# Eight groups of attention heads on eight cores: groups 2 to 7 laid out by DMAs, the weighing moved behind two transposed scores, one weight split moved behind an inverse root

## The chip, the cores and the metric

The kernel runs on all 8 cores of one Trainium2 chip. Each core takes 4 of the 32 batch rows; nothing is exchanged between cores. The metric is the device time of the slowest core in microseconds (us), as the median of several runs.

## The reference, cut to what matters

One gated cross-attention layer and one gated mixture of experts, both behind a layer norm without weights, on x of shape (32, 64, 256), in float32:

```python
x = x + tanh(g_xattn) * attn(layernorm(x), ctx)
x = x + tanh(g_ffn) * moe(layernorm(x))

def attn(x, c):                       # 64 channels, 8 heads of 8 channels, 256 positions
    q, k, v = proj(x, Wq), proj(c, Wk), proj(c, Wv)      # with biases
    q, k = rotary(q), rotary(k)
    p = softmax(q @ k.T / sqrt(8))                        # 256 x 256 for each row and head
    return proj(p @ v, Wo)

def moe(x):                           # 8 experts of 176 hidden units, the best 2 of a channel row
    w = top-2 softmax of x @ Wg.T
    return sum_e w[e] * ((silu(x @ W1[e].T) * (x @ W2[e].T)) @ W3[e].T)
```

## The kernel before, in words

**Tiles.** The 4 batch rows of a core are 2 pairs (2 x 64 channels fill the 128 partitions). A pair has 16 heads, cut into 4 groups of 4 heads; so there are 8 groups, 0 to 3 of pair 0 and 4 to 7 of pair 1. Four heads lie side by side in the 32-partition quarters of `qS` (queries) and `kM` (keys, one masked copy for each head). A float32 operand is held as a rounded part and a rest, whose products are stacked along the contraction, with one more row that takes the row maximum.

**A group's steps.** `score(n, h)` (line 374, 2 matmuls) for 4 heads h; VectorE takes each negative row maximum (`row_max`, line 850). `add_max(n)` (line 384) adds the maxima to the queries in PSUM, ScalarE copies them out (`copy_qm`, line 671), and `score_t(n, h)` (line 398, 2 matmuls) makes the transposed scores, of which ScalarE takes the exponential (`expo`, line 677). `weigh(n, s)` (line 413, 16 matmuls for a group) multiplies the exponentials by the values. For every two groups VectorE transposes, divides and transposes back (`normalise`, 4 steps, lines 858, 861, 865, 869). `project_out(p)` (line 421) follows for a pair, then the residual, the second layer norm (moments at line 881, inverse root on GpSimd, lines 1058 and 1060, scaling at line 885), `turn_x2` (a transposition on TensorE, line 427), a copy and a rest (lines 682 and 891), and the experts: `up` (line 435, 6 matmuls; the first one also gives the gate scores), `choose` and `route` (small VectorE operations on 1 to 8 columns, lines 897 to 921, that end in `wrow`), `tanh` (line 695), `glu_u` (line 925), `glu_v` (line 938), `turn_h` (line 472), `down` (line 482).

**How q and k get into their layout.** Groups 0 to 3 are stacked by selection matmuls (`stack_k` line 340, `stack_q` line 348) and copied to `kM` and `qS` by ScalarE and VectorE (`mask_k`, lines 664 and 840; `copy_q`, line 658). Groups 4 to 7 are laid out by DMAs from SyncE (`lay`, 4 for the keys at line 277, 1 for the queries at line 280), and TensorE then puts the queries into PSUM with one matmul (`place_q`, line 356).

**The order.** Each engine's order is written out by hand, and semaphores join them. All loads of the weights are issued by SyncE (lines 264 and 266), in one queue with the laying DMAs. The expert weights need splitting into a rounded part and a rest on GpSimd: 8 `split_up` (lines 1085 and 1087) and 4 `split_down` (lines 1092 and 1094), two instructions each. GpSimd's order near the middle is: 8 `split_up`, the inverse root of pair 0's second norm, 4 `split_down`, the inverse root of pair 1's. In the loop over groups TensorE issues (lines 555 to 572):

```python
for n in range(GPP, last):
    if n > GPP:
        score(n, 2)
    for s in range(TC):
        weigh(n - 2, s)
    ...
    score_t(n - 1, 0)
    place_q(n)
    score(n, 3)
    score_t(n - 1, 1)
    score(n + 1, 0)
    score_t(n - 1, 2)
    score(n + 1, 1)
    score_t(n - 1, 3)
```

Of the kernel before, what the change touches and what calls it, by code (L numbers as in the profile page):

```python
# [30 lines left out]
P = 128  # L31
PAIRS = B // 2
GH = 4
# [18 lines left out]
TERMS = 4  # L52
HP = GH // 2
# [49 lines left out]
def build(nc, x, ctx_in, w_proj, table_a, table_c, gates, w_o, w_up, w_down, out):  # L103
# [3 lines left out]
    with ExitStack() as stack:  # L107
# [19 lines left out]
        sel_r = sb("sel_r", [P, 4, GPP, P], F32R)  # L127
# [12 lines left out]
        kq_hi, kq_lo = (sb(n, [P, 2, T], F32R) for n in ("kq_hi", "kq_lo"))  # L140
        kq_terms = sb("kq_terms", [P, 2, TERMS, T], F32R)

# [38 lines left out]
        wp_in = [sem("wp_in0"), sem("wp_in1")]  # L181
# [14 lines left out]
        k_laid, q_laid = [sem(f"k_laid{g}") for g in range(GPP)], [sem(f"q_laid{g}") for g in range(GPP)]  # L196
# [19 lines left out]
        WARM_START, WARM_Q, WARM_FIRST = 6, 1, 1  # L216
        GATE = 12
        ROPE, ROPE_TERMS = 5, 6
        ONES_TERM = TERMS - 1

# [4 lines left out]
        def score_bank(n, h):  # L225

            if n < GPP:
                return s_bank[h % 2]
            return (s_bank[0], s_bank[1], stk_bank[1])[(GH * (n - GPP) + h) % 3]

        def q_bank(n):

            if n < GPP:
                return stk_bank[n % 2][:, 0:T]
            return stk_bank[0][:, 0:T]
# [14 lines left out]
        def _(sp):  # L250
            sp.dma_start(xt[:, 0, :], x_d[0]).then_inc(x_in[0], 16)
            sp.dma_start(wp[:, 0:2, :], w_proj[:, 0:2, :]).then_inc(wp_in[0], 16)
            sp.dma_start(tab[:], table_a).then_inc(tab_in, 16)
            sp.dma_start(xt[:, 1, :], x_d[1]).then_inc(x_in[1], 16)
            sp.dma_start(cst[:], table_c).then_inc(cst_in, 16)
# [12 lines left out]
            def lay(n):  # L268

                g, at = n - GPP, n % KBUF  # L270
                sp.wait_ge(scored_t, 4 * (n - KBUF) + 4)
                if g == 0:
                    sp.wait_ge(terms_set, 2)
                    sp.wait_ge(rope[1], ROPE_TERMS)
                for j in range(GH):
                    rows = slice(Q * g + KCH * j, Q * g + KCH * (j + 1))
                    sp.dma_start(kM[Q * j:Q * j + Q, at, j, :].bitcast(F32), kq_terms[rows, 0].bitcast(F32)).then_inc(k_laid[g], 16)
                if g == 0:
                    sp.wait_ge(rope[1], 2 * ROPE_TERMS)
                sp.dma_start(qS[:, at, :].bitcast(F32), kq_terms[Q * g:Q * g + Q, 1].bitcast(F32)).then_inc(q_laid[g], 16)  # L280
# [14 lines left out]
        def _(pe):  # L295
# [33 lines left out]
            def stack_k(n):  # L329
# [3 lines left out]
                if n == 1:  # L333
                    pe.wait_ge(k_masked, HP)
                if n >= 1:
                    pe.wait_ge(k_masked_v, HP * n)
                if n >= 2:
                    pe.wait_ge(qm_copied, n - 1)
                for part, src in enumerate((kq_hi, kq_lo)):
                    mm = pe.matmul(k_stack(n), sel_r[:, 2 + part, n, :], src[:, 0, :],  # L340
# [3 lines left out]
            def stack_q(n):  # L344

                for part, src in enumerate((kq_hi, kq_lo)):
                    pe.wait_ge(rope[0], 2 * ROPE - 2 + part)
                    mm = pe.matmul(stk_bank[n % 2][:, 0:T], sel_r[:, part, n, :], src[:, 1, :],
# [3 lines left out]
            def place_q(n):  # L352

                pe.wait_ge(q_laid[n - GPP], 16)
                pe.wait_ge(qm_copied, n if n > GPP else n - 1)
                pe.matmul(q_bank(n), ident_r[:], qS[:, n % KBUF, :], start=True, stop=True, skip_group_check=True)

            def score(n, h):

                if n < GPP:  # L360
                    pe.wait_ge((k_masked, k_masked_v)[h // HP], HP * n + h % HP + 1)
                if h == 0 and n < GPP:
                    pe.wait_ge(q_copied, n + 1)
                if h == 0 and n >= GPP:
                    pe.wait_ge(k_laid[n - GPP], 16 * GH)
                    pe.wait_ge(q_laid[n - GPP], 16)
                if n >= GPP and (n - GPP) * GH + h == 2:
                    pe.wait_ge(qm_copied, GPP)
                elif n >= GPP and (n - GPP) * GH + h >= 3:
# [8 lines left out]
            def add_max(n):  # L378
# [4 lines left out]
                for t in range(TC):  # L383
                    mm = pe.matmul(q_bank(n)[:, t * P:(t + 1) * P], mpl[:, n // GPP, n % 2, t, :], ident_r[:],
# [17 lines left out]
            def weigh(n, s):  # L402
# [12 lines left out]
                if s == TC - 1:  # L415
                    mm.then_inc(pv_done, 1)

# [90 lines left out]
            for r in range(2):  # L508
                project_q(1, st_bank[0], r)
            score(1, 0)  # L510
# [6 lines left out]
            stack_k(2)  # L517
            stack_q(2)
# [8 lines left out]
            score(2, 2)  # L527
            score_t(1, 0)
            stack_k(3)
            stack_q(3)  # L530
            score(2, 3)
            score_t(1, 1)
            for s in range(TC):
                weigh(0, s)
            score_t(1, 2)
            score(3, 0)
            score_t(1, 3)
            add_max(2)

            score(3, 1)  # L540
            score_t(2, 0)
            score(3, 2)
            score(3, 3)
            score_t(2, 1)
            for s in range(TC):
                weigh(1, s)
            score_t(2, 2)
            score(4, 0)
            score_t(2, 3)
            score(4, 1)  # L550
            add_max(3)
# [3 lines left out]
            for n in range(GPP, last):  # L555
                if n > GPP:
                    score(n, 2)
                for s in range(TC):
# [632 lines left out]
```

## Time and profile before

| what | value |
|---|---|
| median of 3 runs | 87.69 us (87.18 to 87.94) |
| the profiled execution | 86.56 us |
| its span, slowest core (core 0) | 84.8 us (the cores: 83.3 to 84.8) |
| outside the span | 1.76 us |
| busy on core 0: TensorE | 72.2 us, 85% |
| VectorE | 65.8 us, 78% |
| ScalarE | 44.0 us, 52% |
| GpSimd | 46.8 us, 55% |

The span runs from the first to the last instruction of a core. Busy shares are means over stages with different limits. All times below are us from the start of the span, of core 0 where nothing else is said. Matmuls are pipelined, so that two rows of TensorE can overlap.

### The profile page before, as it was taken

What the parts mean: (1) busy time and instruction counts of PE and PEld (TensorE: products, weight loads), DVE (VectorE), ACT (ScalarE), POOL (GpSimd) and SP (SyncE); (2) the same over time, 40 slices, a digit from 0 to 9 for tenths busy, and PEclk for the clock granted to TensorE, in tenths of its full rate; (3) what the DMA queues carried; (4) which work ended last, traced back from release to release, by engine and by line L of the source; (5) the groups of instructions that cost most, each with busy time, mean ns of one, the idle gap of its engine ahead of it and who ended that gap; (6) DMA issues with size and microseconds to landing.
All of it is one profiled execution on the core that took longest, in us unless ns stands there. A gap on an engine that the chain in (4) does not pass through costs nothing.

```text
span 84.8 us, 1585 instructions; the slowest of 8 cores (83.3 to 84.8 us)
## 1 busy us (share of the span) xinstructions
PE 72.2 (85%) x524; PEld 57.4 (68%) x525; DVE 65.8 (78%) x148; ACT 44.0 (52%) x93; POOL 46.8 (55%) x59
## 2 busy tenths in 40 slices
PE   4867768919899989998997899965999999999970
PEld 1135636718767657675864769551999999999960
DVE  5738999998988799979759897999874878478430
ACT  0996897947897565756665709302035042044200
POOL 7980517999999999999928999920210000000000
PEclk9999999999999999999999999998589999999999
DMA  0998999700037565657700000000000000001001
GB/s 11 272 161 251 302 286 310 286 16 0 3 51 120 180 115 184 117 177 119 298 9 0 0 8 0 0 0 0 0 0 0 0 0 0 0 8 62 0 0 62
DMA packets 4679, 7.22 MB, mean 85 GB/s; under 512 B 832, under 2 KB 2880, under 8 KB 4672
## 3 DMA queue, kind: packets, MB, share of 16 engines
q1 hardware_dynamic: 4240, 6.67, 28.7%
q10 hardware_dynamic: 432, 0.46, 2.1%
q8 instruction: 4, 0.07, 0.3%
q14 instruction: 3, 0.02, 0.1%
HBM read 5.82 MB, written 0.26 MB: 72 GB/s over the span
## 4 chain that ended last, share of the span: by engine, by line
PE 56%; DVE 24%; DMA 7%; ACT 4%; issue 4%; SPq 1%; DVEq 0%; ACTq 0%
PE st_bank L398 9%; PE s_bank L435 8%; PE pv_bank L413 7%; DMA tab<-in_table_a_dram 7%; PE stk_bank L435 7%; DVE mpl L850 6%; PE s_bank L374 6%; PE aux L482 5%; PE pv_bank L482 5%; PE st_bank L472 3%; ACT probs L677 3%; DVE kM L840 2%; DVE wrow L921 2%; PE aux L421 2%; PE stk_bank L374 2%
## 5 line engine op out<-in xcount | busy, mean ns | idle before, releaser
L677 ACT ACTIVATE probs<-st_bank 128x512 f32<-128x512 f32 x32 | 18.6, 596 | 11.3 <-PE st_bank L398 10.9
L850 DVE TENSOR_REDUCE mpl<-s_bank 128x2 fp32r<-128x512 f32 x27 | 17.8, 681 | 1.7 <-PE s_bank L374 1.5
L374 PE MATMUL s_bank<-kM,qS 128*128 128x256 f32 x54 | 11.6, 301 | 3.0 <-DVE mpl L850 2.3
L1087 POOL TENSOR_TENSOR wup_lo<-w_raw,wup_hi 128x704 fp32r<-128x704 f32 (+1 forms) x8 | 13.6, 1703 | 0.7
L398 PE MATMUL st_bank<-qM,kM 128*128 128x256 f32 x64 | 13.5, 303 | 0.3 <-ACT qM L671 0.2
L398 PEld LDWEIGHTS st_bank<-qM,kM 128*128 128x128 f32 x64 | 9.6, 188 | 3.6 <-issue 2.7
L374 PEld LDWEIGHTS s_bank<-kM,qS 128*128 128x128 f32 x54 | 8.2, 189 | 4.2 <-issue 3.0
L413 PE MATMUL pv_bank<-probs,vE 128*32 128x256 f32 x128 | 8.6, 385 | 0.6 <-ACT probs L677 0.5
L702 ACT ACTIVATE kM<-st_bank 128x512 fp32r<-128x512 f32 (+1 forms) x6 | 3.4, 564 | 9.6 <-PE st_bank L472 9.6
L1094 POOL TENSOR_TENSOR wdn_lo<-w_raw,wdn_hi 128x704 fp32r<-128x704 f32 x4 | 6.8, 1696 | 0.3
L1085 POOL TENSOR_SCALAR wup_hi<-w_raw 128x704 fp32r<-128x704 f32 (+1 forms) x8 | 6.3, 788 | 0.0
L1058 POOL TENSOR_SCALAR veps<-mv 128x1 f32<-128x1 f32 x4 | 0.9, 224 | 9.3 <-DVE mv L881 6.9
L413 PEld LDWEIGHTS pv_bank<-probs,vE 128*32 128x32 f32 x128 | 3.3, 109 | 3.5 <-ACT probs L677 1.5
L435 PE MATMUL s_bank<-wup_hi,xT_hi 128*128 128x352 f32 (+1 forms) x16 | 4.6, 372 | 1.0 <-DVE rot_b L925 0.7
L633 ACT ACTIVATE kM<-kM 32x768 fp32r<-32x768 f32 (+1 forms) x8 | 5.0, 625 | 0.9 <-DVE kM L960 0.7
L695 ACT ACTIVATE rot_a<-s_bank 128x352 f32<-128x352 f32 x4 | 1.9, 465 | 6.7 <-PE s_bank L435 6.6
L946 DVE TENSOR_TENSOR kM<-st_bank,kM 128x512 fp32r<-128x512 f32 (+1 forms) x6 | 3.9, 644 | 1.6 <-ACT kM L702 1.6
L482 PE MATMUL pv_bank<-wdn_hi,kM 128*128 128x256 f32 x22 | 4.5, 286 | 0.0
L482 PE MATMUL aux<-wdn_hi,kM 128*128 128x256 f32 x22 | 4.5, 289 | 0.0
L435 PE MATMUL stk_bank<-wup_hi,xT_hi 128*128 128x352 f32 x16 | 4.3, 348 | 0.0
L435 PE MATMUL s_bank<-wup_hi,xT_lo 128*128 128x352 f32 (+1 forms) x16 | 4.2, 345 | 0.0
L435 PE MATMUL s_bank<-wup_lo,xT_hi 128*128 128x352 f32 (+1 forms) x16 | 4.2, 345 | 0.0
(127 smaller groups left out, 171.0 us busy)
## 6 DMA issues: line engine op xcount, KB each, us to landing
w_raw<-in_w_up_dram SPq DMA_DIRECT2D x6, 352.0 KB, 9.4
w_raw<-in_w_down_dram SPq DMA_DIRECT2D x4, 352.0 KB, 3.9
w_raw<-in_w_up_dram SPq DMA_DIRECT2D x2, 356.0 KB, 8.5
kM<-kq_terms SPq DMA_DIRECT2D x16, 32.0 KB
qS<-kq_terms SPq DMA_DIRECT2D x4, 128.0 KB, 2.8
cst<-in_table_c_dram SPq DMA_DIRECT2D x1, 324.0 KB, 7.1
tab<-in_table_a_dram SPq DMA_DIRECT2D x1, 258.5 KB, 6.1
ct<-in_ctx_dram ACTq DMA_DIRECT2D x2, 128.0 KB, 4.9
```

The costliest lines, as they stand in the source:

```text
L374: mm = pe.matmul(score_bank(n, h)[:, t * T:(t + 1) * T], qS[:, n % KBUF, t * P:(t + 1) * P], kM[:, n % KBUF, h, :], start=True, stop=True)
L398: mm = pe.matmul(st_bank[h % 2][:, s * T:(s + 1) * T], kM[:, n % KBUF, h, s * P:(s + 1) * P], qM[:, n % 2, :], start=True, stop=True)
L413: mm = pe.matmul(pv_bank[Q * j:Q * j + Q, 0:T], vE[:, p, s, g * GH + j, :], probs[:, n % 2, j, s, :], start=first, stop=last_one)
L435: mm = pe.matmul(to, a[i](k), b[j](k), start=(first and n == 0 and k == 0), stop=(last and n == 2 and k == KD - 1))
L482: mm = pe.matmul(y_bank[p][:, 0:T], a[:, j % HBUF, i * P:(i + 1) * P], w[:, b0 + i, :], start=(b0 + i == 0 and m == 0), stop=(b0 + i == FC ...
L633: nc.scalar.activation(kM[rows, bufs, j, :], kM[rows, bufs, (j + 1) % GH, :].bitcast(F32), ACT.Identity, bias=1.0).then_inc(k_ones, 1)
L677: nc.scalar.activation(probs[:, n % 2, h, :, :].rearrange("p s t -> p (s t)"), st_bank[h % 2][:], ACT.Exp, scale=SCALE).then_inc(exp_done, 1)
L850: nc.vector.tensor_reduce(mpl[:, n // GPP, n % 2, :, Q * h + (ONES_TERM if n // GPP else MROW)], score_bank(n, h)[:].rearrange("p (t s) -> ...
L946: nc.vector.tensor_tensor(hT_lo[:, j % HBUF, 0:n * P], t_bank[j % 2][:, 0:n * P], hT_hi[:, j % HBUF, 0:n * P].bitcast(F32), ALU.subtract). ...
L1085: nc.gpsimd.tensor_scalar(up_piece(wup_hi, i), load_raw(i), 1.0, 0.0, ALU.mult, ALU.add).then_inc(up_rounded, 1)
L1087: nc.gpsimd.tensor_tensor(up_piece(wup_lo, i), load_raw(i), up_piece(wup_hi, i).bitcast(F32), ALU.subtract).then_inc(up_split, 1)
L1094: nc.gpsimd.tensor_tensor(dn_piece(wdn_lo, i), load_raw(UP_LOADS + i), dn_piece(wdn_hi, i).bitcast(F32), ALU.subtract).then_inc(dn_split, 1)
```

## The change

Only groups 0 and 1 are stacked (`STACKED = 2`). Groups 2 to 7 are laid out by DMAs and use `place_q`; for this pair 0's terms also stand in `kq_terms`, with a second rounded copy made on GpSimd (`double`). SyncE issues up-weight loads 0 and 1, lays groups 2 and 3, issues loads 2 to 6, lays groups 4 to 7 and then issues loads 7 to 11. Pair 1's context and the value weights are loaded later, all from SyncE; `project_k(1)` moves behind the first stacking, `project_v` behind `project_q(1)`. One loop holds for groups 2 to 6, in which both halves of `weigh(n - 2)` stand behind the first two transposed scores of group n - 1. `turn_x2(0)`, which stood between the transposed scores of group 6, moves behind `weigh(6)`, ahead of the transposed scores of group 7, and `up(0, 0, 1)` behind two of these. GpSimd makes the inverse root of pair 0's second norm ahead of the eighth `split_up`. VectorE's normalising steps are spread anew.

```diff
@@ sync
             sp.dma_start(tab[:], table_a).then_inc(tab_in, 16)
+            sp.dma_start(cst[:], table_c).then_inc(cst_in, 16)
+            sp.dma_start(ct[:, 1, :], c_d[1]).then_inc(c_in[1], 16)
             sp.dma_start(xt[:, 1, :], x_d[1]).then_inc(x_in[1], 16)
-            sp.dma_start(cst[:], table_c).then_inc(cst_in, 16)
+            sp.dma_start(wp[:, 4, :], w_proj[:, 4, :]).then_inc(wp_in[2], 16)
...
-                g, at = n - GPP, n % KBUF
-                sp.wait_ge(scored_t, 4 * (n - KBUF) + 4)
...
+                p, g, at = n // GPP, n % GPP, n % KBUF
+                if n >= KBUF:
+                    sp.wait_ge(scored_t, 4 * (n - KBUF) + 4)
+                if n == STACKED:
+                    sp.wait_ge(k_zeroed, 3)
+                    sp.wait_ge(k_zeroed3, 1)
+                    sp.wait_ge(k_rest, 1)
+                    sp.wait_ge(doubled, 1)
...
-            for i in range(RAW):
+            sp.wait_ge(terms_set, 2)
+            load(0)
+            load(1)
+            for n in range(STACKED, GPP):
+                lay(n)
+            for i in range(2, RAW):
                 load(i)
-            for g in range(GPP):
-                lay(GPP + g)
-                load(RAW + g)
-            for i in range(RAW + GPP, UP_LOADS + DN_LOADS):
+            for n in range(GPP, GROUPS):
+                lay(n)
+            for i in range(RAW, UP_LOADS + DN_LOADS):
                 load(i)
@@ tensor
             for r in range(2):
                 project_q(0, st_bank[1], r)
-            project_k(1, aux)
-            for p in range(PAIRS):
-                project_v(p)
-
+            warm(WARM_STACK)
             stack_k(0)
             stack_q(0)
+            project_k(1, aux)
...
             for r in range(2):
                 project_q(1, st_bank[0], r)
+            pe.wait_ge(wp_in[2], 16)
+            for p in range(PAIRS):
+                project_v(p)
             score(1, 0)
...
             last = GROUPS - 1
-            for n in range(GPP, last):
-                if n > GPP:
-                    score(n, 2)
-                for s in range(TC):
-                    weigh(n - 2, s)
-                if n == GPP:
-                    score(n, 2)
+            for n in range(STACKED, last):
+                score(n, 2)
                 score_t(n - 1, 0)
+                score_t(n - 1, 1)
+                weigh_both(n - 2)
                 place_q(n)
                 score(n, 3)
-                score_t(n - 1, 1)
+                score_t(n - 1, 2)
                 score(n + 1, 0)
-                score_t(n - 1, 2)
+                score_t(n - 1, 3)
                 score(n + 1, 1)
-                score_t(n - 1, 3)
                 if n == last - 1:
                     project_out(0)
                 add_max(n)
...
             place_q(last)
             score(last, 3)
-            score_t(last - 1, 1)
-            turn_x2(0)
             score_t(last - 1, 2)
             score_t(last - 1, 3)
             add_max(last)
 
 
-            up(0, 0, 1)
-            for s in range(TC):
-                weigh(last - 1, s)
+            weigh_both(last - 1)
+            turn_x2(0)
             score_t(last, 0)
             score_t(last, 1)
+            up(0, 0, 1)
+            score_t(last, 2)
             up(0, 0, 0)
-            score_t(last, 2)
             score_t(last, 3)
@@ scalar
-            for n in range(1, GPP - 1):
-                copy_qm(n - 1)
-                if n >= 2:
-                    expo(n - 2, 3)
-                expo(n - 1, 0)
-                copy_q(n + 1)
-                mask_k(n + 1, 0)
...
-            for n in range(GPP, last):
-                copy_qm(n - 1)
+            for n in range(last):
+                copy_qm(n)
                 for j in range(GH):
-                    expo(n - 1, j)
...
+                    expo(n, j)
+            copy_qm(last)
             copy_x2(0)
-            expo(last - 1, 2)
-            expo(last - 1, 3)
-            copy_qm(last)
             expo(last, 0)
@@ vector
             for n in range(1, GPP):
                 for j in range(GH):
                     row_max(n, j)
-                if n + 1 < GPP:
-                    mask_k(n + 1)
             normalise(0, 0)
+            normalise(0, 1)
...
+            row_max(6, 0)
             normalise(1, 2)
...
+            row_max(7, 3)
+            normalise(2, 0)
             norm_x1(0)
-            row_max(7, 3)
+            normalise(2, 1)
+            normalise(2, 2)
             split_x2(0)
-            for k in range(4):
-                normalise(2, k)
+            normalise(2, 3)
             choose(0)
             route(0)
             glu_u(0)
@@ gpsimd
+            for i in range(2):
+                nc.gpsimd.memset(kq_terms[:, :, i, ONES_TERM, :].bitcast(F32), 1.0 - i).then_inc(terms_set, 1)
             inverse_root(0, ln1, root1, mv, veps, rstd)
...
+            double(0)
...
-            for i in range(UP_LOADS):
+            for i in range(UP_LOADS - 1):
                 split_up(i)
             inverse_root(0, ln2, root2, mv2, veps2, rstd2)
+            split_up(UP_LOADS - 1)
             for i in range(DN_LOADS):
                 split_down(i)
```

`weigh_both(n)` is the two calls of `weigh` for a group. `double(i)` is one GpSimd copy of 256 columns.

## Rows read from the trace of the kernel before

**Rows 1.** The cores: span and mean granted TensorE clock of each

```profile
core 0: 84.8 us, clock 0.980
...
core 3: 83.3 us, clock 1.000
```

**Rows 2.** Stretch: length, busy PE, PEld, DVE, ACT, POOL, clock, DMA, GB/s

```profile
58.50:63.00 4.50, 4.42 (x19) 3.77 (x20) 3.49 (x10) 0.59 (x1) 0.80 (x2) 0.62 0.00 0
```

**Rows 3.** Chain that ended last, 42 to 56 us: start, us, what

```profile
42.74 0.61 PE aux L421 x4
...
55.74 0.45 DVE rot_b L925
```

**Rows 4.** Timeline, 44 to 71 us: start, us, engine, line, operation

```profile
44.35 0.18 DVE L881 BATCH_NORM_AGGREGATE mv<-stats 128x2 f32<-128x6 f32 x1
...
46.57 0.44 PE L427 MATMUL aux<-cst,xn 128*128 128x128 f32 x2 [0.55 <-DVE xn L885]
...
49.79 0.89 DVE L901 TENSOR_TENSOR rt<-top 128x1 f32<-128x1 f32 x1
...
54.03 1.69 POOL L1094 TENSOR_TENSOR wdn_lo<-w_raw,wdn_hi 128x704 fp32r<-128x704 f32 x1
54.19 1.55 DVE L921 TENSOR_TENSOR wrow<-oh 128x8 f32<-128x8 f32 x1
...
70.93 0.17 DVE L921 TENSOR_TENSOR wrow<-oh 128x8 f32<-128x8 f32 x1
```

**Rows 5.** Timeline, 31 to 43 us: the eighth split and one normalising step

```profile
31.37 1.45 DVE L865 TENSOR_TENSOR oT<-oT,rden 128x128 f32<-128x128 f32 x1
...
40.27 0.78 POOL L1085 TENSOR_SCALAR wup_hi<-w_raw 128x704 fp32r<-128x704 f32 x1
...
41.13 1.70 POOL L1087 TENSOR_TENSOR wup_lo<-w_raw,wup_hi 128x704 fp32r<-128x704 f32 x1
```

**Rows 6.** Chain, one weighing of 24 us and one group of 34 to 39 us

```profile
24.39 1.00 PE pv_bank L413 x16
...
34.70 0.61 ACT probs L677
...
35.35 1.07 PE pv_bank L413 x16
36.42 0.43 PE st_bank L398 x2
36.85 0.12 PE stk_bank L356
36.97 0.24 PE s_bank L374 x2
...
38.73 0.61 ACT probs L677
```

**Rows 7.** Timeline, 19 to 48 us: exponentials, one copy, the matmuls behind it

```profile
19.54 0.60 ACT L677 ACTIVATE probs<-st_bank 128x512 f32<-128x512 f32 x1 [1.53 <-PE st_bank L398]
...
26.51 0.38 ACT L671 ACTIVATE qM<-stk_bank 128x256 fp32r<-128x256 f32 x1
...
26.95 0.50 PE L398 MATMUL st_bank<-qM,kM 128*128 128x256 f32 x2 [0.19 <-ACT qM L671]
...
47.32 1.08 ACT L677 ACTIVATE probs<-st_bank 128x512 f32<-128x512 f32 x2
```

**Rows 8.** Timeline, 4 to 22 us: loads, values, key rest, scores, first laying

```profile
4.02 5.75 SPq L264 DMA_DIRECT2D w_raw<-in_w_up_dram  x7
...
8.91 1.05 PE L317 MATMUL pv_bank<-wp,ct 128*128 128x128 f32 x8
...
9.47 0.73 POOL L1105 TENSOR_TENSOR kq_lo<-rot_a,kq_hi 128x256 fp32r<-128x256 f32 x1 [3.35 <-DVE kq_hi L815]
...
18.79 0.47 PE L374 MATMUL s_bank<-kM,qS 128*128 128x256 f32 x2 [1.89 <-DVE mpl L850]
...
21.79 3.05 SPq L277 DMA_DIRECT2D kM<-kq_terms  x4
```

**Rows 9.** DMA issues: KB of one, median us to landing

```profile
qS<-kq_terms SPq DMA_DIRECT2D x4, 128.0 KB, 2.8
```

More of the change, by code:

```diff
@@ L52 @@
 TERMS = 4
+STACKED = 2
 HP = GH // 2
@@ L195, in build @@
         k_rest, terms_set = sem("k_rest"), sem("terms_set")
-        k_laid, q_laid = [sem(f"k_laid{g}") for g in range(GPP)], [sem(f"q_laid{g}") for g in range(GPP)]
+        k_laid, q_laid = ({n: sem(f"{w}_laid{n}") for n in range(STACKED, GROUPS)} for w in "kq")
+        doubled = sem("doubled")
         rope_copied, v_copied = sem("rope_copied"), sem("v_copied")
@@ L416, in weigh, with weigh_both @@
                     mm.then_inc(pv_done, 1)
+            def weigh_both(n):
+                for s in range(TC):
+                    weigh(n, s)
             def project_out(p):
@@ L575, in _ @@
             score(last, 2)
-            for s in range(TC):
-                weigh(last - 2, s)
             score_t(last - 1, 0)
+            score_t(last - 1, 1)
+            weigh_both(last - 2)
             place_q(last)
             score(last, 3)
-            score_t(last - 1, 1)
-            turn_x2(0)
             score_t(last - 1, 2)
@@ L585, in _ @@
             add_max(last)
-            up(0, 0, 1)
-            for s in range(TC):
-                weigh(last - 1, s)
+            weigh_both(last - 1)
+            turn_x2(0)
             score_t(last, 0)
             score_t(last, 1)
+            up(0, 0, 1)
+            score_t(last, 2)
             up(0, 0, 0)
-            score_t(last, 2)
             score_t(last, 3)
             up(0, 1, 0)
-            for s in range(TC):
-                weigh(last, s)
+            weigh_both(last)
             up(0, 1, 1)
@@ L729, in _ @@
             nc.scalar.activation(tg[:], gts[:], ACT.Tanh).then_inc(tanh_g, 1)
-            for g in range(2, GPP):
-                copy_sel(g)
             copy_rope(1)
@@ L993, in _ @@
             row_max(4, 3)
-            row_max(5, 0)
-            row_max(5, 1)
-            row_max(5, 2)
+            for j in range(GH):
+                row_max(5, j)
             normalise(1, 0)
-            row_max(5, 3)
             normalise(1, 1)
+            row_max(6, 0)
             normalise(1, 2)
-            row_max(6, 0)
+            row_max(6, 1)
             normalise(1, 3)
-            row_max(6, 1)
             row_max(6, 2)
@@ L1111, in _ @@
             last.then_inc(v_ones, 1)
-            for i in range(2):
-                nc.gpsimd.memset(kq_terms[:, i, ONES_TERM, :].bitcast(F32), 1.0 - i).then_inc(terms_set, 1)
+            double(1)
             pool.wait_ge(tab_in, 16)
```

143 lines of the change are left out of this document (53 added, 90 removed).

## The prediction

> **What bounds the kernel now.** I read the cores first: core 0 is the slowest with 84.8 us at a mean clock of 0.980, core 3 never dipped and took 83.3 [rows 1]. The windows show where core 0 dipped: from 58.5 to 63 its granted clock is 0.62 on average, that is, part of the stretch at 1.2 instead of 2.4 GHz [rows 2]. So a dip costs 84.8 - 83.3 = 1.5 us, and the slowest core before has one.
>
> Then I read the chain of waits from its end. Behind 55.74 us everything hangs on one instruction: VectorE's `glu_u(0)` [rows 3], which stands in order behind `choose(0)` and `route(0)`. From there `glu_v(0)`, the last two normalised groups, `project_out(1)` and then TensorE's unbroken work follow in a fixed order. What moves 55.74 moves the end one for one.
>
> Why 55.74? The timeline of VectorE beside GpSimd tells it. `wrow` is an addition of 8 columns. It takes 1.55 us, from 54.19 to 55.74; the same addition of pair 1, with GpSimd idle, takes 0.17. Beside the slow one GpSimd runs its last weight split, from 54.03 to 55.72 [rows 4]. The addition ends when GpSimd's instruction ends. Five of the small gate operations from 49.79 on (the first took 0.89 us [rows 4]) end in this way, each with one of GpSimd's last five instructions. So the gate weights are ready when GpSimd has done its last split, and no earlier. Though GpSimd is only 55% busy, it sets the pace here.
>
> And what sets GpSimd? It splits seven and then the eighth up-weight without a pause; the eighth runs from 40.27 to 41.13 + 1.70 = 42.83 [rows 5]. Then it sits idle until the moments of pair 0's second norm at 44.35 + 0.18 = 44.53 [rows 4], does the inverse root and the four down splits, and ends at 55.72. From the moments to its end: 55.72 - 44.53 = 11.19 us.
>
> **The change part by part.**
>
> *GpSimd's order.* The inverse root now comes ahead of the eighth up split. It took that split out of the time in which GpSimd waits anyway and puts it behind the root: + 42.83 - 40.27 = 2.56 us between the moments and GpSimd's end [rows 5]. Its cover (1.70 us of idle before the moments, 44.53 - 42.83) is gone. So the new distance is 11.19 + 2.56 = 13.75 us, and the change has to bring the moments 2.56 us earlier to break even. The question is how much the attention gains.
>
> *The start, up to 19.54 us.* `project_k(1)` and `project_v` leave the stretch ahead of the first stacking. That stretch hangs on VectorE's rotations, so nothing is gained. The values (1.05 us [rows 8]) now stand in the 1.89 us in which TensorE waited ahead of 18.79 [rows 8], which hides them; without that cover they would cost 1.05. `project_k(1)` stands ahead of the first score, where VectorE has other work until its first maximum. I take zero for the start, between -0.3 (a core on which TensorE was late) and +0.3, so the first exponential starts at 19.54 as before [rows 7].
>
> *Groups 0 and 1.* Prices: an exponential 0.60, and two back to back 1.08, so the second starts 0.48 behind the first and overlaps its end by 0.12 [rows 7]; a copy of the queries 0.38, with its hand-over 0.39; the first two matmuls behind such a copy 0.04 + 0.50 [rows 7]; two matmuls in the stream 0.24, a weighing in the stream 1.00, the one of `place_q` 0.12, and 0.19 more for what comes first behind a weighing, as its weights load in the open (0.43 against 0.24) [rows 6]. Then: first exponential ends 20.14; the third transposed score shares its bank and ends 0.04 + 0.50 later, 20.68; exponentials 2 and 3 (the latter needs a score behind the second) end at 21.8. Copy: 21.8 - 0.12 + 0.39 = 22.07. `score(2, 2)` needs a bank which this copy frees: 22.61. Then `score_t(1, 0)` and `(1, 1)` 0.48, weighing 1.00, `place_q` 0.12 + 0.19, `score(2, 3)` and `score_t(1, 2)` 0.48, 0.02, and two exponentials 0.48 + 0.60: 25.98. That is the end of group 1's exponentials.
>
> *The loop.* One group now runs: copy -0.12 + 0.39; first transposed score 0.04 + 0.50; second 0.24; weighing 1.00; `place_q` 0.31; score 0.24; third transposed score 0.24; 0.02; two exponentials 0.48 + 0.60. Sum 3.94 us. Before, one group took 38.73 - 34.70 = 4.03 us [rows 6], as ScalarE sat behind the weighing (0.04 + 1.07 + 0.43 with nothing to do). Now two exponentials run beside it, but a copy and an open weight load came into the cycle: only 0.09 us a group is gained. The greater gain is the stacking of groups 2 and 3, which is gone. Three groups on, group 4's exponentials end at 25.98 + 3 x 3.94 = 37.80, against 38.73 + 0.61 = 39.34: 1.54 earlier.
>
> The Trainium skill (ScalarE: Activation LUTs, What ACT_TABLE_LOAD costs) has back-to-back instructions of this engine overlap by about 93 ns, where the row gives 0.12 us. As an estimate by that page, the period would be some 0.06 us longer and the lead about 0.2 us smaller, the end 89.2 instead of 89.0.
>
> *To the moments.* `project_out(0)` ends 2.84 (the cycle up to the third transposed score) + 3 x 0.24 + 0.61 [rows 3] = 4.17 us later, at 41.97, against 42.74 + 0.61 = 43.35 [rows 3]: lead 1.38. In two of the groups VectorE has both maxima and normalising steps; I take 0.2 off (bounds 0 and 1.4, see the second rival). Lead 1.2, moments at 43.33.
>
> *Sum.* GpSimd ends at 43.33 + 13.75 = 57.08, so `wrow` 57.1 and all that follows come 1.35 us later than 55.74. The span becomes 84.8 + 1.35 = 86.15, the profiled execution 86.56 + 1.35 = 87.9. That execution lies 1.13 below the median of the runs shown, so in terms of the median: 87.69 + 1.35 = 89.0.
>
> *Does the gate chain arrive in time to be held?* `add_max(6)` now waits behind `project_out(0)`: 41.97 + 0.24, copy 0.41, then 0.04 + 0.50 + 0.24 + 1.00 + 0.31 + 0.48 + 0.02 + 1.08: group 6's exponentials end at 46.3. `weigh(6)` 0.04 + 1.07: 47.4. Only then comes `turn_x2(0)`, which stood at 46.57; from it to the first held gate operation it was 49.79 - 46.57 = 3.22 us [rows 4]: 50.6, or 50.8 with the 0.2 of above. GpSimd's fifth instruction from the end starts at 57.08 - 1.69 - 2 x 2.54 = 50.3. So the first gate operation meets the same instruction as before, and the fifth is again released by the last. The margin is 0.5 us.
>
> *DMAs.* Laying groups 2 and 3 puts 10 more DMAs on SyncE's queue, and loads 2 to 6 (5.75 / 7 = 0.82 us of issue each [rows 8]) ahead of laying group 4. The keys' rest is ready at 9.47 + 0.73 = 10.2 [rows 8], the second copy about 0.4 later. A laying takes 3.05 + 0.6. Group 4 is laid at 10.6 + 2 x 3.65 + 5 x 0.82 + 3.05 + 2.8 [rows 8, 9] = 27.9; its first score is due at 25.98 + 2.84 = 28.8. It is hidden by 0.9 us; later groups have more. Up-weight 7 is issued at about 37 and needed at 44. I price it at zero, bounds 0 and +1.0.
>
> **The rivals.**
>
> *The gate chain slips through one instruction earlier (chance 0.15).* This is the other side. If the first gate operation comes before 50.3, it and the four behind it meet instructions one place earlier, and `wrow` ends with GpSimd's last but one, at 57.08 - 1.69 = 55.4 against 55.74. Price -0.35: 87.3, not slower. It decides at a lag of 0.5 us between VectorE and GpSimd. For it: the margin is small. Against it: the chain of `turn_x2` lost its early place, and GpSimd's steps are regular. The Trainium skill (SBUF — State Buffer, Who interferes with whom) states that the port pair which the two share is held for a whole instruction by whichever came first, so that VectorE can also win; by that rule five wins in a row are needed to pass at once, and the trace shows five losses.
>
> *The lead is lost in VectorE (0.15).* A multiplication of `normalise` took 1.45 us beside GpSimd's split [rows 5]. If one such meets the maxima of group 4 or 6, `add_max` is late, and up to 1.2 us of lead goes: +1.2 on the forecast, 90.2.
>
> *A second clock dip (0.10).* TensorE has less to do ahead of the stacking and waits longer ahead of `project_out(1)`. A core that dips in both places pays 1.5 us once more, in part hidden early: +1.0, 90.0. The early wait of 1.89 us is filled, which speaks against it.
>
> *Laying is late (0.05).* The queue of above slips by a microsecond or more: +1.0, 90.0.
>
> *The loop runs at TensorE's own pace (0.07).* With the open loads hidden, a group takes about 3.4 us; three groups give 1.5 more: 89.0 - 1.5 = 87.5, or somewhat below if the start gains too.
>
> **How the numbers follow.** The forecast, 0.48: 89.0, in its own range of 88.3 to 89.8. A measurement of this kernel can tell about 1%, 0.9 us, from no change. Slower by over 1% (above 88.6): most of the forecast and the three late rivals, with something kept back for errors of mine in the chain, 0.65. Within 1%: the low end of the forecast and most of the two early rivals, 0.23. Faster: the rest, 0.12. The range from 87.1 to 90.6 holds the early rivals at its lower end and the late ones at its upper end.
>
> **What would show it right or wrong.** Right: the moments (line 881) about 1.2 us earlier, near 43.3; the eighth up split behind the root; GpSimd's last split ending near 57.1, with `wrow` ending within 0.05 us of it; four exponentials of a group in pairs, with a gap between the second and the third, at 3.9 to 4.0 us a group; TensorE waiting for `glu_u(0)` and `att` longer than before. Wrong: moments at 42.0 or earlier; `wrow` ending with another instruction than GpSimd's last; a chain of waits through the laying DMAs.

## The result, and the profile after

The changed kernel takes 90.38 us (median of 4 runs, 89.83 to 90.67), the kernel before beside it 87.45 us (87.18 to 87.94). The ratio is 1.029, with a 95% interval of 1.016 to 1.042: slower, by about 3%, and by 1.6% at the lower end of the interval. Medians here are over all executions, ratios over those that were not in the chip's second, slower state. The forecast was 89.0, in its own range of 88.3 to 89.8, and 87.1 to 90.6 with the rivals. The profiled execution took 89.83 us, 3.27 more than the one of before.

The cores come first again, beside [rows 1]: span and mean granted clock of each.

```profile
core 0: 87.1 us, clock 0.980
...
core 7: 88.0 us, clock 0.961
```

Core 0 answers to core 0 of before: 87.1 against 84.8, with the same clock, so its 2.3 us are work that comes later. The same is seen without any dip: core 5 took 85.5 at a clock of 0.999, where [rows 1] has 83.3. Core 7 is the slowest, with twice the loss of clock. The slices of the page for core 7 show where (tenths of full speed, slices of 2.2 us):

```profile
PEclk9999957999999999999999999999659999999999
```

There is one dip near 11 to 15 us and one near 62 to 66. The same is seen in stretches: first two of core 0, then two of core 7 (columns as in [rows 2]).

```profile
56.00:60.00 4.00, 2.08 (x12) 1.53 (x10) 3.79 (x9) 0.13 (x1) 1.94 (x2) 1.00 0.00 0
60.00:64.00 4.00, 3.12 (x11) 2.32 (x12) 3.32 (x9) 0.33 (x1) 0.67 (x2) 0.62 0.00 0
```

```profile
8.00:12.00 4.00, 2.02 (x8) 1.06 (x7) 3.77 (x10) 2.01 (x4) 1.85 (x5) 0.87 0.72 228
12.00:16.00 4.00, 4.00 (x21) 3.30 (x20) 2.83 (x8) 2.10 (x6) 2.31 (x5) 0.70 0.36 63
```

In 56 to 60 us TensorE of core 0 was busy for 2.08 us of 4, at the full clock of 2.4 GHz; behind that a part of the stretch ran at 1.2 GHz.

Now the chain of core 0 where the prediction's path lies (start, us, what):

```profile
38.74 1.70 DVE oT L823
...
42.53 0.58 PE aux L439 x4
...
48.71 0.38 PE aux L445 x2
...
51.72 1.31 DVE rt L859
...
56.51 1.53 DVE wrow L879
58.05 0.44 DVE rot_b L883
...
60.88 1.07 PE aux L439 x4
```

In the changed kernel L823 is the multiplication of `normalise`, L439 `project_out`, L445 `turn_x2`, L859 and L879 the first held gate operation and `wrow`, L883 `glu_u`. `glu_u(0)` starts at 58.05 where [rows 3] had 55.74: 2.3 us later, and the span is 2.3 longer. What delays the gate operations is seen by putting GpSimd's rows and VectorE's rows of core 0 side by side:

```profile
51.32 1.69 POOL L1056 TENSOR_TENSOR wdn_lo<-w_raw,wdn_hi 128x704 fp32r<-128x704 f32 x1
52.98 0.78 POOL L1054 TENSOR_SCALAR wdn_hi<-w_raw 128x704 fp32r<-128x704 f32 x1
53.84 1.68 POOL L1056 TENSOR_TENSOR wdn_lo<-w_raw,wdn_hi 128x704 fp32r<-128x704 f32 x1
55.49 0.77 POOL L1054 TENSOR_SCALAR wdn_hi<-w_raw 128x704 fp32r<-128x704 f32 x1
56.35 1.68 POOL L1056 TENSOR_TENSOR wdn_lo<-w_raw,wdn_hi 128x704 fp32r<-128x704 f32 x1
```

```profile
51.72 1.31 DVE L859 TENSOR_TENSOR rt<-top 128x1 f32<-128x1 f32 x1
...
53.21 0.57 DVE L862 CAST idxf<-idx 128x2 f32<-128x2 uint32 x1
...
53.86 0.16 DVE L870 RECIPROCAL rt<-rt 128x1 f32<-128x1 f32 x1
...
54.19 1.35 DVE L873 SCALAR_TENSOR_TENSOR rt<-rt,tgh 128x1 f32<-128x1 f32 x1
55.57 0.91 DVE L876 TENSOR_SCALAR oh<-cst,idxf,rt 128x8 f32<-128x8 f32 x2
56.51 1.53 DVE L879 TENSOR_TENSOR wrow<-oh 128x8 f32<-128x8 f32 x1
```

GpSimd's five instructions end at 53.01, 53.76, 55.52, 56.26 and 58.03. The difference ends at 53.03, the cast at 53.78, L873 at 55.54, and `wrow` at 58.04. The first of the two in L876 met the fourth (the two together took 0.91). So there are five held operations, one for each GpSimd instruction. The Trainium skill (SBUF — State Buffer, Who interferes with whom) says that the pair of ports is an exclusive lock for a whole instruction, asked for by an operation with two SBUF inputs while GpSimd reads SBUF. The ends of the difference, of L873 and of `wrow`, which have two such inputs, agree with it. The cast and L876 read one tile each (L876 with two columns as scalars); that they are held too is what the rows show.

### The profile page after: what moved, and what is told of

Read it like the earlier page. It is cut to its first block, busy times and chain, and to the rows that moved or that the text cites. A ratio compares the mean times of both kernels' runs of the same rounds, so it can differ in the third digit from the quotient of the medians.

```text
span 88.0 us, 1572 instructions; the slowest of 8 cores (85.5 to 88.0 us)
## 1 busy us (share of the span) xinstructions
PE 73.4 (83%) x522; PEld 58.0 (66%) x522; DVE 64.2 (73%) x144; ACT 37.9 (43%) x81; POOL 47.3 (54%) x61
## 4 chain that ended last, share of the span: by engine, by line
PE 53%; DVE 27%; ACT 7%; POOL 6%; issue 4%; DVEq 0%; ACTq 0%; POOLq 0%
PE s_bank L453 8%; PE st_bank L412 7%; PE pv_bank L427 7%; PE stk_bank L453 7%; DVE mpl L809 6%; ACT probs L662 5%; PE aux L500 5%; PE pv_bank L500 4%; PE st_bank L490 3%; PE s_bank L388 3%; POOL vE L1063 2%; PE aux L320 2%; ACT qM L656 2%; DVE oT L823 2%; PE stk_bank L369 2%
## 5 line engine op out<-in xcount | busy, mean ns | idle before, releaser
L662 ACT ACTIVATE probs<-st_bank 128x512 f32<-128x512 f32 x32 | 17.6, 596 | 10.9 <-PE st_bank L412 10.9
L809 DVE TENSOR_REDUCE mpl<-s_bank 128x2 fp32r<-128x512 f32 x24 | 15.6, 679 | 6.2 <-PE s_bank L388 6.1
L412 PE MATMUL st_bank<-qM,kM 128*128 128x256 f32 x64 | 12.2, 293 | 1.1 <-ACT qM L656 0.9
L388 PE MATMUL s_bank<-kM,qS 128*128 128x256 f32 x48 | 10.7, 314 | 1.1 <-DVE mpl L809 0.9
L809 DVE TENSOR_REDUCE mpl<-stk_bank 128x2 fp32r<-128x512 f32 x8 | 5.4, 675 | 1.3 <-PE stk_bank L388 1.3
L315 PE MATMUL s_bank<-zeros_b 128*128 128x512 bf16 x10 | 3.9, 530 | 1.2 <-DVE zeros_b L911 1.2
L453 PEld LDWEIGHTS s_bank<-wup_hi,xT_hi 128*128 128x128 f32 x16 | 2.7, 204 | 3.3 <-issue 2.6
```

Source lines behind the costliest of these rows:

```text
L315: pe.matmul(to[:], zeros_b[:, 0:P], zeros_b[:], start=True, stop=True)
L388: mm = pe.matmul(score_bank(n, h)[:, t * T:(t + 1) * T], qS[:, n % KBUF, t * P:(t + 1) * P], kM[:, n % KBUF, h, :], start=True, stop=True)
L412: mm = pe.matmul(st_bank[h % 2][:, s * T:(s + 1) * T], kM[:, n % KBUF, h, s * P:(s + 1) * P], qM[:, n % 2, :], start=True, stop=True)
L453: mm = pe.matmul(to, a[i](k), b[j](k), start=(first and n == 0 and k == 0), stop=(last and n == 2 and k == KD - 1))
L662: nc.scalar.activation(probs[:, n % 2, h, :, :].rearrange("p s t -> p (s t)"), st_bank[h % 2][:], ACT.Exp, scale=SCALE).then_inc(exp_done, 1)
L809: nc.vector.tensor_reduce(mpl[:, n >= STACKED, n % 2, :, row], score_bank(n, h)[:].rearrange("p (t s) -> p t s", t=TC), AX.X, ALU.max, neg ...
```

## The experiments

All times are medians. Kernels e1 to e4, e5 to e8 and e9 to e12 ran beside the kernel before, which took 87.56, 87.23 and 86.87 us. Of a kernel's profile one core with a full early clock is read.

**e1: the changed kernel with GpSimd's old order.**

```diff
-            for i in range(UP_LOADS - 1):
+            for i in range(UP_LOADS):
                 split_up(i)
             inverse_root(0, ln2, root2, mv2, veps2, rstd2)
-            split_up(UP_LOADS - 1)
```

> The changed kernel with GpSimd's old order (eighth up split ahead of the inverse root). Theory (GpSimd's last split releases the gate weights): the moments stay at 44.3 us, the last split ends at about 55.5 instead of 58.0. The first gate operation arrives at 51.7, one instruction later than before, so the fifth finds GpSimd idle and wrow ends at about 56.2: 1.8 us less than the changed kernel, some 88.6 us. Rival (the attention's order and the later turn_x2 cost the time): still 90.4 us.

Measured: 87.37 us (86.05 to 88.46). Core 1, VectorE:

```profile
51.73 1.31 DVE L859 TENSOR_TENSOR rt<-top 128x1 f32<-128x1 f32 x1
...
56.10 0.17 DVE L879 TENSOR_TENSOR wrow<-oh 128x8 f32<-128x8 f32 x1
```

The chain arrives as late as in the changed kernel, but GpSimd has only three instructions left for it (they end at 53.02, 53.77 and 55.53), and `wrow` runs free and ends at 56.27. The late `turn_x2(0)` alone costs 0.5 us at `wrow` (0.7 when counted from the moments). The time is 3.0 us below the changed kernel and 1.2 below what I expected, more than the 1.8 us of `wrow`. No core of this execution has a late dip, as here on core 1:

```profile
56.00:60.00 4.00, 2.94 (x18) 2.07 (x17) 3.66 (x12) 0.46 (x1) 0.00 (x0) 1.00 0.00 0
60.00:64.00 4.00, 4.00 (x30) 3.96 (x29) 3.25 (x10) 1.46 (x4) 0.80 (x2) 1.00 0.00 0
```

The other three executions do have cores that lost clock: 1, 5 and 4 of 8. The changed kernel has 7, 7, 8 and 6.

**e2: the kernel before with GpSimd's new order** (the diff of e1 the other way round).

> The kernel before with nothing but GpSimd's new order. Theory: moments at 44.5 us as before, last split ends 2.56 us later, near 58.3, wrow with it, and the time is 2.5 us more than before: about 90.0 us, ratio 1.028. Rival (GpSimd is off the path): 87.4 us, ratio 1.00.

Measured: 88.71 us (88.46 to 88.90), 1.3 below what my theory wanted, and still 1.15 above the kernel before beside it (87.56). Core 0, the third down split and `wrow`:

```profile
54.37 1.69 POOL L1094 TENSOR_TENSOR wdn_lo<-w_raw,wdn_hi 128x704 fp32r<-128x704 f32 x1
```

```profile
54.53 1.56 DVE L921 TENSOR_TENSOR wrow<-oh 128x8 f32<-128x8 f32 x1
...
58.01 0.72 DVE L865 TENSOR_TENSOR oT<-oT,rden 128x128 f32<-128x128 f32 x1
```

`wrow` ends at 56.09 with the third split (56.06), not with the last (58.58). "No earlier than GpSimd's last split" has fallen: the chain takes five GpSimd instructions, counted from where it arrives. What the fourth split holds here is the multiplication of `normalise`, 0.72 instead of 0.29 us, and `project_out(1)` with it. So the new order alone isn't free: its cost is small, but it is there.

**e3: the changed kernel with the normalising steps of region 1 around the last maximum of group 5**, where TensorE doesn't wait for maxima.

```diff
-            for j in range(GH):
+            for j in range(GH - 1):
                 row_max(5, j)
             normalise(1, 0)
             normalise(1, 1)
-
-            row_max(6, 0)
+            row_max(5, 3)
             normalise(1, 2)
-            row_max(6, 1)
             normalise(1, 3)
+
+            row_max(6, 0)
+            row_max(6, 1)
             row_max(6, 2)
```

> The changed kernel with the four normalising steps of groups 2 and 3 around the last maximum of group 5 instead of between the maxima of group 6. Theory (the multiplication that waited 1.8 us for GpSimd ahead of group 6's maxima ate the lead): moments at 43.4 to 43.7 us instead of 44.3 and the time 0.6 to 0.9 us less, about 89.6. Rival (TensorE's and ScalarE's loop sets the moments): 44.3 and 90.4.

Measured: 90.21 us (89.90 to 92.14). On core 0 the multiplication takes 0.45 us, at 37.77, the moments are ready at 43.87 instead of 44.32 and `wrow` at 57.62 instead of 58.04. I had expected 89.6. The place of the loss is shown; the 0.4 us are not visible in the median.

**e4: the kernel before, in which GpSimd waits for pair 0's gate weights ahead of its third down split.**

```diff
             for i in range(DN_LOADS):
+                if i == 2:
+                    pool.wait_ge(gate[0], GATE)
                 split_down(i)
```

> The kernel before, with GpSimd waiting for the gate weights ahead of its third down split. Theory (the shared port holds the small gate operations): the gate operations take 0.15 to 0.5 us each from about 50.7 on, wrow ends at 53.3 instead of 55.7; the normalising of groups 6 and 7 then waits for its weighing (54.4), project_out(1) starts near 56.6 instead of 58.6, and the time is 2.0 us less, about 85.4, or less still if the late clock dip goes. Rival (the gate operations are slow by themselves or by their waits for each other): wrow still at 55.7 or later, as the splits come later: 87.4 or more.

Measured: 84.79 us (84.71 to 85.08), a ratio of 0.972 (0.964 to 0.980). Core 4, GpSimd's resumption and VectorE:

```profile
53.95 0.78 POOL L1092 TENSOR_SCALAR wdn_hi<-w_raw 128x704 fp32r<-128x704 f32 x1 [2.74 <-DVE wrow L921]
```

```profile
53.69 0.17 DVE L921 TENSOR_TENSOR wrow<-oh 128x8 f32<-128x8 f32 x1
...
55.80 0.85 DVE L865 TENSOR_TENSOR oT<-oT,rden 128x128 f32<-128x128 f32 x1
```

GpSimd stands still for 2.74 us, and the kernel is 2.8% faster. Of the 3.53 us from the first gate operation to the end of `wrow`, 0.83 are now a wait for ScalarE. The next held operation stands at 55.80, beside the resumed split.

**e5: the changed kernel with `turn_x2(0)` and what hangs on it where they were before; e6: that, with GpSimd's old order.** e5's edit on TensorE (ScalarE's and VectorE's order follow it, as before):

```diff
             score(last, 3)
+            turn_x2(0)
             score_t(last - 1, 2)
...
-            weigh_both(last - 1)
-            turn_x2(0)
+            up(0, 0, 1)
+            weigh_both(last - 1)
             score_t(last, 0)
             score_t(last, 1)
-            up(0, 0, 1)
-            score_t(last, 2)
             up(0, 0, 0)
+            score_t(last, 2)
             score_t(last, 3)
```

> The changed kernel with turn_x2(0), its copy, its rest and the scaling ahead of it put back where the kernel before has them; GpSimd keeps the new order. Theory A (the gate operations take five of GpSimd's instructions from when they arrive): they arrive at about 49.6 us instead of 51.7, in the first down split, wrow ends at 55.5 with the third down split and not with the last (58.0), and the time is 2.2 us less than the changed kernel's, about 88.2. Theory B (as predicted: GpSimd's last split releases them): wrow stays at 58.0 and the time at 90.4.

> As e5, and GpSimd's old order too. Theory A: wrow at 55.5 as in e5, now with the last split; the time within 0.5 us of e5 and 0.7 below e1, since GpSimd's order costs little once the gate operations arrive early. Theory B: 2.5 us below e5.

Measured: e5 86.91 us (86.19 to 89.02), 3.5 below the changed kernel and 1.3 below what I expected; e6 87.30 (86.41 to 87.65). In e5 (core 3) the chain arrives at 49.73, meets the end of the first down split, and `wrow` ends at 55.68 with the third; the fourth ends at 58.18. With either of the two orders the end is nearly that of the kernel before.

e6 also shows what GpSimd's new order was covering. In the changed kernel the load of the eighth up-weight comes late in SyncE's queue. With the old order GpSimd waits for it: 0.41 us on e6's core 3, but 3.42 on core 4, a core with an early dip:

```profile
44.24 0.78 POOL L1046 TENSOR_SCALAR wup_hi<-w_raw 128x704 fp32r<-128x704 f32 x1 [3.42 <-DMA w_raw<-in_w_up_dram]
```

There pair 0's inverse root comes late, and `wrow` ends 12.96 us behind the moments instead of 11.21.

**e7: the changed kernel with the weighing ahead of the first transposed score; e8: with seven warming matmuls ahead of the first stacking instead of three** (`WARM_STACK` 7).

```diff
                 score(n, 2)
+                weigh_both(n - 2)
                 score_t(n - 1, 0)
-                score_t(n - 1, 1)
-                weigh_both(n - 2)
                 place_q(n)
```

> The changed kernel with both halves of the weighing ahead of the first transposed score in every group, as in the kernel before. Theory (the new order gains 0.04 to 0.1 us a group): a group takes 4.03 instead of 3.99 us, moments at 44.5 instead of 44.3, the time 0.2 us more, not to be told from the changed kernel: 90.4 to 90.8. Rival (the new order costs, by the open weight load and the copy in the cycle): the moments come earlier and the time falls.

> The changed kernel with seven instead of three warming matmuls ahead of the first stacking. Theory (the dip of some cores at 12 to 16 us comes from TensorE's idle stretch ahead of the stacking): no core shows less than the full clock at 12 to 16 us, the slowest core loses the 1 us of the early dip, about 89.4. Rival: where TensorE starts late, the four more matmuls delay the stacking, and the time stays at 90.4 or grows.

Measured: e7 90.53 us (89.96 to 93.16), a group 4.04 us on core 0 (exponentials ending at 27.21 and 31.25), moments at 44.52. The new loop, at 3.99, is worth 0.05 us a group. But its first pass is worth more. From the first exponential to the end of group 1's it is 7.2 us in e7 and 6.66 in the changed kernel, so by group 4 the new loop has gained about 0.7. The moments hide this, as on e7's core 0 the multiplication that took 1.79 in the changed kernel was free (0.28). e8 90.24 (89.58 to 90.56): no core is below full clock between 8 and 16 us, yet the time stays, where I had expected 89.4. The late dip remains, on core 6 in two stretches in a row:

```profile
60.00:64.00 4.00, 2.94 (x12) 1.92 (x11) 3.64 (x11) 0.46 (x1) 0.18 (x1) 0.57 0.00 0
64.00:68.00 4.00, 4.00 (x17) 3.93 (x17) 1.86 (x5) 1.06 (x2) 0.62 (x2) 0.57 0.00 0
```

**e9: the kernel before with only the late tail and GpSimd's new order** (e5's edit the other way round, and e2's).

> The kernel before with the changed kernel's late tail (turn_x2(0) and what hangs on it behind weigh(6)) and its GpSimd order, and nothing else of the change. Theory A (these two edits together are the whole loss; the attention's new loop, the laying of groups 2 and 3 and the later projections give almost nothing): rt starts near 51.8, wrow ends near 58.0 to 58.5, project_out(1) starts near 61 to 61.5, time 90.0 to 91.0, like the changed kernel's 90.4. Rival B (something in the start or the loop of the change costs time too, an early clock dip for instance): 88.7 to 89.5, about a microsecond below the changed kernel.

Measured: 90.82 us (90.38 to 94.24). These two edits alone, on the kernel before, cost 3.95 us against the 86.87 beside them, so they make the whole loss; laying, loop and later projections add nothing to it.

**e10: the changed kernel with a pause of GpSimd** (e4's wait, ahead of the second down split).

> The changed kernel, in which GpSimd waits for the gate weights of pair 0 ahead of its second down split: the four latest splits cannot hold the gate chain any more, though the chain arrives as late as before. Theory A (the loss is the hold by GpSimd's instructions): the gate operations take 0.1 to 0.2 us each, rt starts near 51.7, wrow ends near 54.5 to 55.2, project_out(1) starts near 58.3, and the time is 86.5 to 87.5, 3 us below the changed kernel. Rival B (the loss is the late arrival itself, and the hold is hidden by other work): wrow early, but project_out(1) stays near 60.5 and the time at 90.

Measured: 86.49 us (85.72 to 87.58). On core 1 the chain arrives as late as ever (51.75), and `wrow` ends at 53.64, 4.4 us earlier than in the changed kernel. `project_out(1)` starts at 57.15, 3.7 earlier, 1.1 more than expected. But against e1's core 1 (59.10, span 83.7) that start is 1.95 us earlier and the span, 83.5, only 0.2 shorter. The chain tells why:

```profile
59.69 1.72 POOL wdn_lo L1056
61.41 0.09 issue
61.49 0.23 POOL veps L1015
...
62.41 0.42 DVE xn L843
```

Pair 1's moments were ready at 59.20. Its inverse root stands behind the last down split and came 2 us late: a new wait, made by the pause.

**e11: the changed kernel with the early tail (e5), GpSimd's old order, e3's normalising and e4's pause.**

> The changed kernel with the early tail, GpSimd's old order, the normalising steps of region 1 put around the last maximum of group 5, and GpSimd's pause ahead of its third down split. It asks whether the change's attention (groups 2 and 3 laid, weighing behind two transposed scores) is worth anything once the hold is gone. Theory A (the gate chain alone sets the end; it arrives 0.2 to 0.5 us earlier than in the kernel before): wrow ends near 53.4 and the time is 84.2 to 84.8, equal to the kernel before with the pause (84.8) or up to 0.5 below it. Rival B (the attention's lead of 0.8 us at the last exponentials comes through now): 83.5 to 84.1. Rival C (the start of the change costs a clock dip): 85.3 or more.

Measured: 84.70 us (83.36 to 86.61). Its profile holds two kinds of cores:

```profile
core 0: 80.5 us, clock 0.999
core 1: 82.7 us, clock 0.979
```

Core 0, 8 to 16 us, and then core 1:

```profile
8.00:12.00 4.00, 2.86 (x11) 1.52 (x10) 3.77 (x11) 2.02 (x5) 1.86 (x5) 1.00 0.66 216
12.00:16.00 4.00, 3.77 (x24) 3.11 (x23) 3.90 (x9) 2.42 (x7) 2.58 (x5) 1.00 0.38 59
...
8.00:12.00 4.00, 1.89 (x8) 1.02 (x7) 3.77 (x10) 2.01 (x4) 1.85 (x5) 0.93 0.70 225
12.00:16.00 4.00, 4.00 (x21) 3.46 (x20) 2.82 (x8) 1.88 (x6) 2.33 (x5) 0.64 0.36 63
```

Five cores need 80.5 to 80.8 us (rival B: the attention's lead comes through, moments at 43.65), three have the early dip and need 82.4 to 83.2 (rival C). Not all of that is the clock: on these three GpSimd also waits 2.3 to 3.0 us for the eighth up-weight (0.3 to 0.8 on the others), and `wrow` ends 8.9 to 9.6 us behind the moments instead of 8.8. The slowest core is the metric, so the lead is paid back.

**e12: the kernel before, with a longer pause** and pair 1's inverse root ahead of the last split.

```diff
-            for i in range(DN_LOADS):
+            for i in range(DN_LOADS - 1):
+                if i == 2:
+                    pool.wait_ge(norm_steps, 4 * REGIONS - 1)
                 split_down(i)
             inverse_root(1, ln2, root2, mv2, veps2, rstd2)
+            split_down(DN_LOADS - 1)
```

> The kernel before, in which GpSimd waits ahead of its third down split until the last normalising multiplication of region 3 is done, and makes pair 1's inverse root ahead of the fourth split. Against the pause that ends with wrow (84.8): Theory A (the multiplication took 0.85 instead of 0.45 us only because the resumed split held it, and project_out(1) hangs on it): it takes 0.45, project_out(1) starts 0.4 us earlier, near 56.9, and the time is 84.2 to 84.6. Rival B (the later down splits now meet other VectorE operations or TensorE's down matmuls): equal to 84.8 or up to 0.5 above.

Measured: 84.44 us (83.83 to 84.65), a ratio of 0.975 (0.971 to 0.979). Core 1: `att` is done 0.56 us earlier behind the gate chain's start than in e4, but `project_out(1)` only 0.27: it now stands behind the six matmuls of an `up`, in order.

```profile
55.84 0.29 DVE L865 TENSOR_TENSOR oT<-oT,rden 128x128 f32<-128x128 f32 x1
...
56.22 0.78 POOL L1092 TENSOR_SCALAR wdn_hi<-w_raw 128x704 fp32r<-128x704 f32 x1 [4.98 <-DVE oT L865]
...
57.05 0.20 PEld L421 LDWEIGHTS aux<-att,wo 128*64 128x64 f32 x4 [0.22 <-issue]
```

e4, e11 and e12 beat both kernels; between them the runs do not decide.

**Together.** The third and fourth columns are of one core and measured from its moments, so that a start that is early or late drops out. The last two count the cores of all executions whose mean clock stood at 0.996 or more, and give their median span (for the kernel before, the executions beside e1 to e12, three medians). They leave the dips out.

| kernel | `turn_x2(0)`, GpSimd's order | end of `wrow` | start of `project_out(1)` | median | cores that kept the clock | their median span |
|---|---|---|---|---|---|---|
| before, core 0 | early, old | +11.21 | +14.05 | 87.45 | 110 of 264 | 83.6 to 84.0 |
| e6, core 3 | early, old | +11.21 | +14.05 | 87.30 | 45 of 80 | 83.2 |
| e2, core 0 | early, new | +11.24 | +14.50 | 88.71 | 11 of 32 | 84.3 |
| e5, core 3 | early, new | +11.21 | +14.48 | 86.91 | 27 of 40 | 83.6 |
| e1, core 1 | late, old | +11.94 | +14.77 | 87.37 | 22 of 32 | 83.9 |
| after, core 0 | late, new | +13.72 | +16.56 | 90.38 | 4 of 32 | 85.6 |
| e9, core 0 | late, new | +13.75 | +16.59 | 90.82 | 9 of 32 | 86.0 |
| e4, core 4 | early, old, pause | +8.78 | +12.20 | 84.79 | 17 of 32 | 82.1 |
| e10, core 1 | late, new, pause | +9.30 | +12.81 | 86.49 | 54 of 80 | 83.6 |

For `wrow`, the new order alone costs nothing, the late `turn_x2(0)` alone 0.7 us, both 2.5. For `project_out(1)` it is 0.45, 0.7 and 2.5, and the spans without a dip agree: e5 lies 0.4 above e6, and e9 2.4 above the kernel before. An order that leaves GpSimd more work costs little while the gate chain is early, and a late chain costs little while GpSimd is about to end.

The last columns also split the loss. Without a dip the changed kernel is 1.6 to 2.0 us longer than the kernel before. The other 1 us or so of the 2.9 goes with the clock: 28 of its 32 cores lost some, 154 of 264 before. In e2, too, only 0.3 of the 1.15 us are there without a dip.

## Why the prediction was right, and where it was wrong

**Right: the end hangs one for one on `glu_u(0)`.** It came 2.3 us later, and so did `project_out(1)` (58.58 to 60.88) and core 0's end.

**Missed in total: the forecast had about half of the loss.** It had 1.35 us (87.69 to 89.0), and 2.9 were measured. 90.38 lies outside its own range of 88.3 to 89.8. It lies in the part of the wide range that was kept for the late rivals, and two of these came about in part, as told below.

**Right in the number, wrong in the rule behind it: 13.75 us from the moments to `wrow`.** Measured: 13.72. But the prediction put the added 2.56 down to GpSimd's order alone, by its first part's step "the gate weights are ready when GpSimd has done its last split, and no earlier". e2 and e5 showed that this step fails: with the new order and an early chain `wrow` ended with the third down split, and the distance stayed at 11.2. The arrival of the chain, which I treated only as a check of a margin, is the other half of the cause. In the changed kernel itself, that check held: the first gate operation came 7.40 us behind the moments (7.5 forecast) and 0.40 behind the start of the fifth instruction from the end, and `wrow` ended with the last. The first rival had this mechanism right (a chain that arrives an instruction earlier ends an instruction earlier); e5 is that case, by two instructions.

**Missed in size: the moments at 43.33.** They came at 44.32 on core 0, only 0.2 us before those of [rows 4]. The start was as predicted (first exponential at 19.57 against 19.54), group 1's exponentials ended at 26.23 instead of 25.98, and a group took 3.99 us instead of 3.94 (group 3's end at 34.20, group 2's at 30.21), so group 4 ended at 38.19 instead of 37.80, 0.39 late. `project_out(0)` ended at 43.11 instead of 41.97, 1.14 late, and 0.2 of this had been set aside. The other 0.75 us went to the second rival: the multiplication at 38.65 stood behind a GpSimd split that had begun 0.05 us earlier, took 1.79, and made the maxima of group 6 late. On core 6 the order was the other way:

```profile
38.81 1.82 POOL L1049 TENSOR_TENSOR wup_lo<-w_raw,wup_hi 128x704 fp32r<-128x704 f32 x1
```

```profile
38.80 0.27 DVE L823 TENSOR_TENSOR oT<-oT,rden 128x128 f32<-128x128 f32 x1
```

VectorE came 0.01 us earlier and kept its 0.27 us, and that core's moments were ready at 43.69. The Trainium skill (SBUF — State Buffer, Who interferes with whom) says that issue order decides who blocks; these two cores of one execution agree. In e3 the multiplication was moved by an edit, and on core 0 it took 0.45.

**Missed: a second clock dip** (the third rival, given 0.10). Core 7 has one at 12 to 16 us, and its `project_out(1)` starts at 61.85, 0.97 behind core 0's. It began its exponentials 1.03 late (20.60), and lost 0.6 more at group 4 by a multiplication that took 1.43 (the second rival again). It got that back at 40.38, where core 0's took 1.79 and its own 0.42. So the profiled span adds up: 1.35 as forecast, 0.95 of lead that did not arrive (58.04 - 57.1), 0.9 on core 7, together 3.2 = 88.0 - 84.8. This last term is one of this execution: in e8 the early dip is gone, the slowest core has a longer late one, and the median is the same. That the dips together carry about 1 us of the loss is shown by the cores without one; how much each carries, and what makes one core dip and not another, stays open.

**Right: the DMAs and the pace of the loop.** No wait for a laying DMA stands among the waits of any core, and the exponentials come in pairs. The gain of the loop per group is as small as predicted (0.05 us by e7, 0.09 forecast).

**Turned round: where the lead comes from.** By the prediction the greater gain was the stacking of groups 2 and 3, which is gone. Group 4's exponentials ended 1.14 us earlier than before (38.19 against 39.33). e7, which has the laying but not the new loop, keeps 0.4 to 0.5 of that, counted from the first exponential; about 0.7 come from the weighing's new place, mostly in the first pass. The lead as a whole is real, and is seen once nothing eats it: e11's core 0 has its moments at 43.65.

## What to carry to other kernels

Where small VectorE operations run beside GpSimd's long ones, count how many can be held and how many GpSimd instructions are still to come from their arrival on; here the chain ended with as many of these instructions as the lesser of the two (five in the changed kernel, three in e1). Moving either side alone tells nothing of moving both, so one reads the gap between the two, not each by itself. And an engine that is "free" to run ahead may be better stopped: a wait of 2.7 us on GpSimd made this kernel 2.8% faster, as long as nothing urgent stands behind the stopped work in its order.

## What the hardware showed that I had not expected

- Not every small operation is held. Beside the split that runs from 53.84 to 55.52 the reciprocal took 0.16 us, and L873, with two inputs from SBUF, 1.35.
- The core whose TensorE was less busy kept the clock: core 4 of the changed kernel was busy for 1.80 us of 4 in 8 to 12 us and kept the full clock, core 7 for 2.02 and had 0.87 there and 0.70 in the next stretch. Core 4's first stretch:

```profile
8.00:12.00 4.00, 1.80 (x8) 0.89 (x7) 3.80 (x10) 2.01 (x4) 1.86 (x5) 1.00 0.79 258
```

- Removing a wait made dips rarer: from the changed kernel to e1, `project_out(1)` moved by 1.8 us and the time by 3.0, and 10 of 32 cores lost clock instead of 28. Why is not shown.
- An operation that comes first is not held. On e6's core 4 the difference began 0.06 us ahead of a GpSimd instruction (52.87) and took 0.16, not 1.31:

```profile
52.81 0.16 DVE L860 TENSOR_TENSOR rt<-top 128x1 f32<-128x1 f32 x1
```
